# A three-layer diffusion block on one core: side work ahead of the main products, maxima of four rows, a divided exponential

## The chip, the cores and the metric

The kernel runs on one core of one Trainium2 chip. The metric is the device time of one execution in microseconds (us). Names of engines: PE is TensorE (PEld its weight loads), DVE is VectorE, ACT is ScalarE, POOL is GpSimd, SP is SyncE, which issues the DMAs.

## The reference

x is (4, 512, 288), one condition row per sample. Four steps follow one another. A rotation comes first; then three transformer layers with adaptive normalization, 16 heads of 18, and an MLP of 1152. Layer 2 normalizes q and k per head and uses the exact Gelu; layer 3 has four experts of which two are taken.

```python
U, _ = jnp.linalg.qr(P)                       # P: (288, 64)
R = expm(skew(silu(cond) @ W.T + b))          # (4, 64, 64)
x = x + ((x @ U) @ R - x @ U) @ U.T
for layer in (1, 2, 3):
    sh1, sc1, g1, sh2, sc2, g2 = split(silu(cond) @ W_ada + b_ada, 6)
    h = ln(x) * (1 + sc1) + sh1
    q, k, v = h @ W_qkv + b_qkv               # layer 2: q = ln(q), k = ln(k) per head
    x = x + g1 * (softmax(q k^T / sqrt(18)) v @ W_proj + b_proj)
    h = ln(x) * (1 + sc2) + sh2
    x = x + g2 * (gelu(h @ W1 + b1) @ W2 + b2)   # layer 3: sum over the two best of four experts,
                                                 # weights exp(logit - max) over their sum
```

## The kernel before, in words

Each engine has a program of its own, written out in Python; semaphores order them against each other.

**Factorization** (up to the first `phase_over`). The QR of P and the matrix exponential run side by side. A loop over D + LEAD = 67 columns makes the factor: on DVE `column(j)` (L1037 to L1057) takes the row that PE spread over the partitions (L1580, L1581), and updates `GT` (L1053), which the next spread reads. It also writes `RG` (L1057), from which POOL takes a power in `root_pair` (L863) and ACT a scaled row `G2` in `row_scale` (L1363); that row is used three columns later. Between the columns stand side jobs, placed by the table in `background_work()`: slots of columns, each with a kind. `exp` is a round of the exponential: PE does eight 64x64 products (L1626), ACT copies the result from PSUM (`exp_copy`, L1387), DVE adds a unit matrix (`add_unit`, L1063). There are 19 rounds, one in every second column. The 64 partitions of each `half` hold one sample. `high` (ACT, L1348) and `split` (DVE, `low_third`, L1071) divide the first layer's weights into a high part of type fp32r and the rest.

**Ticks.** After the factorization everything is ordered by one list, `TICKS`: opening ticks, then for each layer attention ticks (16 steps, four heads of one sample each, of eight ticks) and MLP ticks (two for each tile of 128 hidden columns by 512 tokens: 36 tiles in layers 1 and 2, 144 in layer 3). `items()` gives side work to ticks: `ln1`, `ln2` (transposition of normalized rows and scaling), `qk`, `tok`, `v`, `proj`, `max`, `gate`, `split` and others; `LAG` shifts it per engine. Each engine walks through the ticks, does the main work of the tick and its part of the side work. All side work of PE that ends in PSUM uses bank 7, so each waits for the evacuation of the one before (`misc_free`).

**Attention tick.** PE computes two score tiles in the key orientation (`key_scores`, L1729), two in the query orientation of two steps later (`query_scores`, L1711), and now and then `values` (L1743). ACT takes the exponentials (L1539), DVE the negated row maxima of the query orientation (L1127), which go to `negmax`. The kind `max` turns a step's maxima into rows: PE transposes `negmax` (L1833), ACT copies the result to `mrow` (L1498), and SP writes it by four DMAs as an additional row of `QK` (`place_max`, L754). The key scores of the step, one step later, use it.

**MLP tile.** In the even tick PE computes the hidden product of seven passes in fp32r (`hidden`, L1690) into bank 4, ACT takes Gelu (L1550), DVE divides it (L1316, L1318) into high and low parts. In the odd tick PE does twelve products of the tile before the last one (`back`, L1774). The next `hidden` waits for Gelu (`f_free`). Side work stands behind these on PE and ACT:

```python
if what == "m" and u == 1 and s >= 2:   # PE; on ACT: u == 0 and gelu_tile(l, s)
    back(l, s - 2)
for key in todo[tick]:
    work(*key)
```

In the expert layer the kind `gate` computes the logits (28 products, L1690 with Wg), DVE chooses (`choose`), POOL raises e to the logits (`gexp`, L963) and DVE weighs. At the end of each group of nine tiles DVE adds the result to the rows (`finish`, L1137 first), and the next group's first `back` waits for that.

## Time and profile before

| | us |
|---|---|
| three runs | 1898.47, 1909.26, 1914.87 |
| median | 1909.26 |
| the profiled execution, own time | 1909.26 |
| its span | 1906.8 |
| PE busy | 1743.5 (91%) |
| DVE busy | 1160.1 (61%) |
| ACT busy | 913.9 (48%) |
| POOL busy | 576.4 (30%) |
| mean granted TensorE clock | 0.956 of full speed |

The own time holds the span and some 2.5 us around it. Busy shares are means over stages with different limits: the factorization ends about 130 us after the start, layer 1's attention runs from about 194 to 420 us, its MLP to 600, layer 2 to 1110, layer 3's attention to 1385, and its MLP to the end.

### The profile page before, as it was taken

How to read it: one execution, taken by the hardware profiler on the slowest of the kernel's cores; microseconds unless marked ns; L12 is line 12 of the kernel's file. 1: busy time of each engine (PE TensorE's matmuls, PEld its weight loads, DVE VectorE, ACT ScalarE, POOL GpSimd, SP SyncE). 2: the span in 40 equal slices, each digit the busy share in tenths (PEclk: the TensorE clock that was granted, in tenths of full speed). 3: DMA queues.
4: the chain of work that ended last, by engine and by line, in shares of the span. 5: the costliest groups of instructions: out<-in, count | busy, mean ns of one | idle time of the engine just before them, and what ended most of it. 6: DMA issues, size and time to landing. Idle time of an engine off the chain costs nothing.

```text
span 1906.8 us, 27931 instructions
## 1 busy us (share of the span) xinstructions
PE 1743.5 (91%) x9838; PEld 1143.5 (60%) x9838; DVE 1160.1 (61%) x2573; ACT 913.9 (48%) x1635; POOL 576.4 (30%) x567
## 2 busy tenths in 40 slices
PE   6876899988997889988999999999899999999998
PEld 2443444433896634443378664443388899999997
DVE  7863777773555677767346667777335555555454
ACT  2323476667463477765645257666733322222221
POOL 4432122214654324331446232322423301101000
PEclk9999799999999889998899999999889899999999
DMA  7201333231001222323100223333110000100000
GB/s 243 79 2 62 105 103 96 85 111 48 11 1 52 90 88 69 107 74 97 48 11 11 78 79 109 90 96 114 29 38 19 19 25 20 44 10 29 1 26 25
DMA packets 65867, 116.49 MB, mean 61 GB/s; under 512 B 9444, under 2 KB 25236, under 8 KB 65440
## 3 DMA queue, kind: packets, MB, share of 16 engines
q1 hardware_dynamic: 65728, 114.71, 19.6%
q8 instruction: 79, 1.29, 0.3%
q14 instruction: 60, 0.48, 0.1%
HBM read 83.46 MB, written 30.73 MB: 60 GB/s over the span
## 4 chain that ended last, share of the span: by engine, by line
PE 69%; DVE 9%; ACT 7%; DMA 5%; issue 4%; POOL 3%; SPq 2%; DVEq 0%; ACTq 0%; POOLq 0%
PE ps L1690 25%; PE ps L1774 16%; PE ps L1743 8%; PE ps L1729 7%; PE ps L1838 6%; PE ps L1711 4%; DMA heads_t<-stage 2%; ACT Pr L1539 2%; PE ps L1814 1%; DVE negmax L1127 1%; ACT HQ L1514 1%; DVE GT L1053 1%; DMA QK<-heads_t 1%; ACT act L1513 1%; PE ps L1580 1%
## 5 line engine op out<-in xcount | busy, mean ns | idle before, releaser
L1127 DVE TENSOR_REDUCE negmax<-ps 128x1 f32<-128x512 f32 x768 | 488.3, 680 | 220.6 <-PE ps L1711 216.7
L1539 ACT ACTIVATE Pr<-ps 128x512 f32<-128x512 f32 x768 | 410.2, 602 | 207.8 <-PE ps L1729 207.7
L1550 ACT ACTIVATE g<-ps,b1col 128x512 f32<-128x512 f32 x216 | 148.5, 688 | 462.6 <-PE ps L1690 460.0
L1316 DVE CAST G<-g 128x512 fp32r<-128x512 f32 x216 | 124.9, 578 | 281.9 <-ACT g L1550 281.3
L1729 PE MATMUL ps<-QK 55*128 55x512 f32 x768 | 241.0, 513 | 39.4 <-ACT Pr L1539 29.7
L1774 PE MATMUL ps<-W2a,G 128*128 128x288 f32 x1728 | 263.6, 303 | 5.1 <-DVE rowt L1137 5.1
L1774 PEld LDWEIGHTS ps<-W2a,G 128*128 128x128 f32 x1728 | 248.2, 192 | 19.4 <-DVE G L1318 7.9
L1743 PE MATMUL ps<-Pr,V 128*32 128x512 f32 x1536 | 222.0, 652 | 0.0
L1729 PEld LDWEIGHTS ps<-QK 55*128 55x128 f32 x768 | 92.9, 191 | 205.5 <-ACT Pr L1539 109.4
L1711 PE MATMUL ps<-QK 54*128 54x512 f32 x768 | 194.8, 439 | 20.0 <-DMA QK<-HQ 9.2
L1318 DVE TENSOR_TENSOR G<-g,G 128x512 fp32r<-128x512 f32 x216 | 169.4, 784 | 7.4
L1690 PE MATMUL ps<-HQ,W1a 128*128 128x512 f32 (+1 forms) x504 | 137.6, 414 | 7.3 <-ACT g L1550 5.8
L922 POOL TENSOR_TENSOR stage<-act,stage 126x512 fp32r<-126x512 f32 (+1 forms) x60 | 77.2, 1287 | 205.9 <-ACT stage L1531 166.3
L1774 PEld LDWEIGHTS ps<-W2b,G 128*128 128x128 f32 x864 | 123.5, 188 | 6.3
L1774 PE MATMUL ps<-W2b,G 128*128 128x288 f32 x864 | 126.9, 296 | 0.0
L1838 PE MATMUL ps<-WP,oT 128*128 128x288 f32 x384 | 123.1, 451 | 0.1
L1711 PEld LDWEIGHTS ps<-QK 54*128 54x128 f32 x768 | 94.7, 195 | 45.5 <-DVE negmax L1127 23.2
L1690 PEld LDWEIGHTS ps<-HQ,W1a 128*128 128x128 f32 (+1 forms) x504 | 94.7, 197 | 30.2 <-ACT g L1550 9.7
L922 POOL TENSOR_TENSOR HQ<-act,HQ 128x512 fp32r<-128x512 f32 (+1 forms) x54 | 69.6, 1288 | 135.9 <-ACT HQ L1514 122.7
L1838 PEld LDWEIGHTS ps<-WP,oT 128*128 128x128 f32 x384 | 70.7, 201 | 65.0 <-issue 31.4
L1690 PEld LDWEIGHTS ps<-WQ,HQ 128*128 128x128 f32 (+1 forms) x560 | 80.6, 196 | 42.1 <-issue 14.0
L1690 PE MATMUL ps<-WQ,HQ 128*128 128x288 f32 (+1 forms) x560 | 98.1, 316 | 7.9 <-ACT stage L1531 3.3
(221 smaller groups left out, 2241.7 us busy)
## 6 DMA issues: line engine op xcount, KB each, us to landing
QK<-heads_t SPq DMA_DIRECT2D x192, 144.0 KB
heads_t<-stage SPq DMA_DIRECT2D x96, 252.0 KB
QK<-heads_t SPq DMA_DIRECT2D x192, 72.0 KB
raw<-in_w SPq DMA_DIRECT2D x18, 432.0 KB
raw<-in_w SPq DMA_DIRECT2D x12, 576.0 KB
WA<-in_ada_w SPq DMA_DIRECT2D x3, 1728.0 KB
heads_t<-stage SPq DMA_DIRECT2D x24, 144.0 KB
QK<-W1a SPq DMA_DIRECT2D x192, 2.0 KB
```

Of the source, the lines that this page charges most:

```text
L922: pool.tensor_tensor(lo, act32[rows, h % 2, :], hi.bitcast(F32), ALU.subtract).then_inc(low_done, 1)
L1127: dve.tensor_reduce(negmax[:, m % 2, h, t:t + 1], ps[:, row_bank(l, s, i), :], AX, ALU.max, negate=True).then_inc(a_free, 1)
L1316: dve.tensor_copy(G[:, n % 3, 0, :], g32[:, n % 2, :]).then_inc(g_hi, 1)
L1318: dve.tensor_tensor(G[:, n % 3, 1, :], g32[:, n % 2, :], G[:, n % 3, 0, :].bitcast(F32), ALU.subtract).then_inc(g_lo, 1)
L1539: act.activation(Pr[:, t % 2, 2 * half + pair, :], ps[:, (16 * s + u) % 3, :], ACT.Exp, scale=SCALE).then_inc(b_free, 1)
L1550: act.activation(g32[:, n % 2, :], ps[:, 4, :], ACT.Gelu if l == 1 else ACT.Gelu_apprx_tanh, bias=b1col[:, e, s % FT:s % FT + 1]).then_inc ...
L1690: ins = mm(o, lhs(w, h, rows[w]), rhs(w, h, rows[w]), start=p == 0, stop=p == 6)
L1711: mm(ps[:, row_bank(l, s, i), :], QK[r:r + QROW, g, 0, pair, 128 * t:128 * t + 128], QK[r:r + QROW, g, 1, pair, :], start=True, stop=True) ...
L1729: mm(ps[:, k % 3, :], QK[r:r + QROW + 1, g, 1, pair, 128 * t:128 * t + 128], QK[r:r + QROW + 1, g, 0, pair, :], start=True, stop=True).the ...
L1743: ins = mm(ps[32 * i:32 * i + 32, 6, :], V[:, s // 4 % 2, t, c:c + 32], Pr[:, t % 2, i, :], start=t == 0, stop=t == TT - 1)
L1774: ins = mm(ps[:, t, 0:C], G[:, n % 3, x, 128 * t:128 * t + 128], W2[e % 2][:, w, ft, :], start=ft == 0 and p == 0, stop=ft == FT - 1 and p ...
L1838: ins = mm(bank[:, 0:C], oT[:, (STEPS * l + 4 * i + g) % 5, 128 * k:128 * k + 128], WP[:, g, :], start=g == 0, stop=g == 3)
```

## The change

It does seven things.

1. On PE and ACT the side work of an MLP tick stands ahead of `back` and ahead of `gelu_tile`.
2. The maxima of a step are stored as [t, h] instead of [h, t]; four transpositions of 128x4 give four rows of 512, where one of 128x16 gave 16 rows of 128. ACT copies 4x512 instead of 16x128, and each of the four DMAs moves one row of 512.
3. The side jobs of the exponential are divided by halves of 64 partitions (`add_unit`, `exp_copy`, `skew_turn`, `skew_spread`), and the halves use PSUM banks 6 and 7 instead of bank 6 alone.
4. The low parts of the first layer's weights are computed by POOL in one instruction for each of the three pieces, in the loop of roots, instead of nine thirds on DVE.
5. In `column` the wait for the scaled row stands one instruction later.
6. The exponential of the gate is an Exp on ACT instead of a power on POOL.
7. The bias copy stands in slot 49 instead of 55.

```diff
-        mrow = W1[0][96:112, 4, 0:256].rearrange("p (z n) -> p z n", z=2)
+        mrow = W1[0][96:100, 4, 0:2 * N].rearrange("p (z n) -> p z n", z=2)
...
-        negmax = rest("negmax", [128, 2, 4, TT])
+        negmax = rest("negmax", [128, 2, TT, 4])
...
-                    sp.dma_start(QK[row:row + 1, s % 4, 0, i % 2, :].bitcast(F32).rearrange("o (t n) -> o t n", t=TT),
-                                 mrow[TT * i:TT * i + TT, m % 2, :].bitcast(F32)).then_inc(mrow_in[m % 2], 16)
+                    sp.dma_start(QK[row:row + 1, s % 4, 0, i % 2, :].bitcast(F32),
+                                 mrow[i:i + 1, m % 2, :].bitcast(F32)).then_inc(mrow_in[m % 2], 16)
...
             for j in range(D):
                 root_pair(j)
+                for slot, kind, *args in BACKGROUND:
+                    if kind == "split" and slot == j:
+                        low_weights(*args)
...
-                elif kind == "gexp":
-
-                    pool.wait_ge(logits, i + 1)
-                    pool.tensor_tensor(tmp4[:, 1, :, :], euler[:, :, :], tmp4[:, 0, :, :], ALU.pow).then_inc(cw_exp, 1)
-                    pool.wait_ge(cw_exp, i + 1)
...
-                if 0 <= t < D - 1:
-                    dve.wait_ge(g_scaled, t + 1)
                 dve.wait_ge(spread_done, j + 1)
                 dve.tensor_scalar(sh, alpha, 0.0, 0.5, ALU.is_ge, ALU.subtract).then_inc(dve_done, 1)
...
+                if t >= 0:
+                    dve.wait_ge(g_scaled, t + 1)
                 dve.wait_ge(dve_done, signed)
...
-                dve.wait_ge(exp_ev, r + 1)
-                dve.tensor_tensor(EM[:, r % 2].rearrange("p x b j -> p (x b) j"), EX[:, r % 2].rearrange("p x b j -> p (x b) j"),
-                                  one[:, :].unsqueeze(1).broadcast_to([128, 4, D]), ALU.add).then_inc(exp_add, 1)
+                for z in range(2):
+                    h = half(z)
+                    dve.wait_ge(exp_ev, 2 * r + z + 1)
+                    dve.tensor_tensor(EM[h, r % 2].rearrange("p x b j -> p (x b) j"), EX[h, r % 2].rearrange("p x b j -> p (x b) j"),
+                                      one[h, :].unsqueeze(1).broadcast_to([D, 4, D]), ALU.add).then_inc(exp_add, 1)
...
-                    if kind == "split" and slot == j:
-                        low_third(*args)
...
-                act.wait_ge(exp_mm, 2 * r + 2)
-                act.activation(EX[:, (r + 1) % 2].rearrange("p x b j -> p (x b j)"), ps[:, 6, 0:4 * D], ACT.Copy, scale=k).then_inc(exp_ev, 1)
+                for z in range(2):
+                    act.wait_ge(exp_mm, 2 * r + z + 1)
+                    act.activation(EX[half(z), (r + 1) % 2].rearrange("p x b j -> p (x b j)"), ps[half(z), 6 + z, 0:4 * D],
+                                   ACT.Copy, scale=k).then_inc(exp_ev, 1)
...
+                if kind == "gexp":
+                    act.wait_ge(logits, i + 1)
+                    act.activation(tmp4[:, 1, :, :], tmp4[:, 0, :, :], ACT.Exp).then_inc(cw_exp, 1)
+                    return
...
-                    act.activation(mrow[:, m % 2, :], bank[0:16, 0:128], ACT.Copy).then_inc(misc_free, 1)
+                    act.activation(mrow[:, m % 2, :], bank[0:4], ACT.Copy).then_inc(misc_free, 1)
...
+                for key in todo[tick]:
+                    work(*key)
                 if what == "m" and u == 0 and s < EXPERTS[l] * B * FT:
                     gelu_tile(l, s)
-                for key in todo[tick]:
-                    work(*key)
...
-                    ins = pe.transpose(bank[0:16, 0:128], negmax[:, (STEPS * l + i) % 2, :, :].rearrange("p h t -> p (h t)"), ident[:, :])
+                    for t in range(TT):
+                        ins = pe.transpose(bank[0:4, 128 * t:128 * t + 128], negmax[:, (STEPS * l + i) % 2, t, :], ident[:, :])
...
+                for key in todo[tick]:
+                    work(*key)
                 if what == "m" and u == 1 and s >= 2:
                     back(l, s - 2)
-                for key in todo[tick]:
-                    work(*key)
...
-    fixed += [(t, "high", n) for n, t in enumerate((27, 31, 45))] + [(t + 2 * k, "split", n, k) for n, t in enumerate((28, 34, 48)) for k in range(3)]
-    fixed += [(55, "bias", 0)]
+    fixed += [(t, "high", n) for n, t in enumerate((27, 31, 45))] + [(t, "split", n) for n, t in enumerate((28, 32, 46))]
+    fixed += [(49, "bias", 0)]
```

On POOL, the loop of roots in the factorization; roots is the power of `root_pair`, WQ the low part of the weights. Before:

```order
L853 COPY pick<-ident 32x4 x4
L855 TENSOR_TENSOR unit_125<-unit_129 128x64
L863 TENSOR_TENSOR roots<-RG,halves 64x2 x64
L876 TENSOR_TENSOR rootd<-roots,unit_125 64x64
L900 MEMSET HQ 2x512
```

And now:

```order
L852 TENSOR_TENSOR unit_124<-unit_128 128x64
L860 TENSOR_TENSOR roots<-RG,halves 64x2 x29
L868 TENSOR_TENSOR WQ<-raw,WQ 128x864
L860 TENSOR_TENSOR roots<-RG,halves 64x2 x4
L868 TENSOR_TENSOR WQ<-raw,WQ 128x864
L860 TENSOR_TENSOR roots<-RG,halves 64x2 x14
L868 TENSOR_TENSOR WQ<-raw,WQ 34x864
L860 TENSOR_TENSOR roots<-RG,halves 64x2 x17
L876 TENSOR_TENSOR rootd<-roots,unit_124 64x64
```

Three subtractions have moved from DVE into the chain of powers, behind the 29th, the 33rd and the 47th.

On PE, the first MLP tiles of layer 1: x7 with W1a is `hidden`, x12 with W2a is `back`, WP a projection, ident,xn the transpositions of `ln2`. Before:

```order
L1690 MATMUL ps<-HQ,W1a 128x512 x7
L1838 MATMUL ps<-WP,oT 128x288 x4
L1774 MATMUL ps<-W2a,G 128x288 x12
L1814 MATMUL ps<-ident,xn 128x128 x4
L1690 MATMUL ps<-HQ,W1a 128x512 x7
L1838 MATMUL ps<-WP,oT 128x288 x4
L1774 MATMUL ps<-W2a,G 128x288 x12
L1814 MATMUL ps<-ident,xn 128x128 x4
```

And now:

```order
L1682 MATMUL ps<-HQ,W1a 128x512 x7
L1831 MATMUL ps<-WP,oT 128x288 x4
L1806 MATMUL ps<-ident,xn 128x128 x4
L1766 MATMUL ps<-W2a,G 128x288 x12
L1682 MATMUL ps<-HQ,W1a 128x512 x7
L1831 MATMUL ps<-WP,oT 128x288 x4
L1806 MATMUL ps<-ident,xn 128x128 x4
L1766 MATMUL ps<-W2a,G 128x288 x12
```

The projection and the transpositions, which stood on both sides of `back`, now stand next to each other ahead of it.

On ACT, the second group of tiles of layer 3, first expert: g is Gelu, act and HQ_58 the two evacuations of `ln2`, tmp the gate's exponential, xn the scaled rows, W1b a weight copy. Before:

```order
L1550 ACTIVATE g_63<-ps,b1col 128x512 x6
L1348 ACTIVATE W1b<-raw 128x1152
L1550 ACTIVATE g_63<-ps,b1col 128x512 x2
L1435 ACTIVATE xn<-X,shift,rstd 128x288 x4
L1440 ACTIVATE xn<-xn 128x4x64
L1550 ACTIVATE g_63<-ps,b1col 128x512
L1513 ACTIVATE act_82<-ps,ada 128x512
L1514 ACTIVATE HQ_58<-ps,ada 128x512
L1348 ACTIVATE W1b<-raw 128x1152
L1550 ACTIVATE g_63<-ps,b1col 128x512
```

And now:

```order
L1542 ACTIVATE g_63<-ps,b1col 128x512 x5
L1482 ACT_TABLE_LOAD
L1482 ACTIVATE tmp_98<-tmp_98 128x16
L1333 ACTIVATE W1b<-raw 128x1152
L1542 ACT_TABLE_LOAD
L1542 ACTIVATE g_63<-ps,b1col 128x512 x2
L1423 ACTIVATE xn<-X,shift,rstd 128x288 x4
L1428 ACTIVATE xn<-xn 128x4x64
L1542 ACTIVATE g_63<-ps,b1col 128x512
L1505 ACTIVATE act_81<-ps,ada 128x512
L1506 ACTIVATE HQ_58<-ps,ada 128x512
L1333 ACTIVATE W1b<-raw 128x1152
```

One Gelu fewer stands ahead of each piece of side work: the weight copy, the scaled rows and the evacuations come before the Gelu of their tick, and two table loads enclose the gate's exponential.

## Rows read from the trace of the kernel before

**Rows 1.** Windows: length; busy PE, PEld, DVE, ACT, POOL; granted clock; DMA share, GB/s

```profile
194.00:420.00 226.00, 213.28 (x1135) 95.23 (x1139) 168.47 (x299) 146.10 (x279) 54.76 (x53) 0.95 0.33 100
420.00:600.00 180.00, 164.09 (x925) 121.53 (x917) 86.66 (x165) 100.45 (x165) 92.86 (x86) 0.97 0.10 29
195.00:219.00 24.00, 20.11 (x61) 9.82 (x60) 14.54 (x23) 8.12 (x14) 3.79 (x3) 0.52 0.31 94
```

**Rows 2.** Groups by line: busy us, mean ns of one, idle before them

```profile
L1530 ACT ACTIVATE act<-ps 126x512 f32<-126x512 f32 (+1 forms) x40 | 23.8, 596 | 32.4 <-PE ps L1690 24.1 <-DMA heads_t<-stage 4.7
...
L1266 DVE TENSOR_TENSOR ptmp<-ps,agate 128x288 f32<-128x288 f32 x48 | 22.0, 458 | 69.2 <-PE ps L1838 69.2
...
L871 POOL TENSOR_TENSOR WQ<-raw,WQ 128x864 fp32r<-128x864 f32 (+1 forms) x6 | 13.5, 2248 | 3.2 <-ACT WQ L1348 3.1
```

**Rows 3.** Timeline of DVE: start, length, line, tiles; two columns of the factorization

```profile
24.13 0.29 DVE L1053 SCALAR_TENSOR_TENSOR GT<-W,small,GT 128x64 f32<-128x64 f32 x1
...
25.98 0.28 DVE L1053 SCALAR_TENSOR_TENSOR GT<-W,small,GT 128x64 f32<-128x64 f32 x1
...
62.06 0.28 DVE L1053 SCALAR_TENSOR_TENSOR GT<-W,small,GT 128x64 f32<-128x64 f32 x1
...
62.59 0.43 DVE L1063 TENSOR_TENSOR EM<-EX,unit 128x256 f32<-128x256 f32 x1
...
62.93 0.15 DVE L1032 TENSOR_TENSOR small<-GT,under 128x1 f32<-128x1 f32 x1
...
63.91 0.28 DVE L1053 SCALAR_TENSOR_TENSOR GT<-W,small,GT 128x64 f32<-128x64 f32 x1
```

**Rows 4.** Timeline of layer 3's second group, and all instructions of line 1206

```profile
1449.10 2.67 POOL L871 TENSOR_TENSOR W1b<-raw,W1b 128x1152 fp32r<-128x1152 f32 x1 [7.24 <-ACT W1b L1348]
...
1449.52 2.29 DVE L1206 TENSOR_TENSOR cw<-tmp,top 128x16 f32<-128x16 f32 x1
...
L1206 DVE TENSOR_TENSOR cw<-tmp,top x4: 175/314/2289, 1404.4 to 1529.9; 128x16 f32<-128x16 f32 x4
```

**Rows 5.** Timeline of a tick with `max`, attention of layer 3

```profile
1218.95 0.28 PE L1833 MATMUL ps<-ident,negmax 128*16 128x128 f32 x1
...
1219.16 0.50 PE L1729 MATMUL ps<-QK 55*128 55x512 f32 x2
...
1219.26 0.27 ACT L1498 ACTIVATE W1a<-ps 16x128 fp32r<-16x128 f32 x1 [0.37 <-PE ps L1833]
...
1219.82 1.19 PE L1690 MATMUL ps<-WQ,HQ 128*128 128x288 f32 x7
```

**Rows 6.** Timeline of an MLP tile with `ln1` in its even tick

```profile
1111.66 0.60 PE L1814 MATMUL ps<-ident,xn 128*128 128x128 f32 x4
...
1111.87 0.69 ACT L1550 ACTIVATE g<-ps,b1col 128x512 f32<-128x512 f32 x1 [1.61 <-PE ps L1690]
...
1112.02 1.84 PE L1774 MATMUL ps<-W2a,G 128*128 128x288 f32 x12
...
1112.45 0.77 ACT L1513 ACTIVATE act<-ps,ada 128x512 f32<-128x512 f32 x1
...
1113.11 0.78 ACT L1514 ACTIVATE HQ<-ps,ada 128x512 fp32r<-128x512 f32 x1
...
1113.70 1.77 PE L1690 MATMUL ps<-HMq,W1a 128*128 128x512 f32 x7
```

**Rows 7.** Timeline of the first tiles of layer 3's MLP

```profile
1386.29 1.28 ACT L1550 ACT_TABLE_LOAD   x1 [1.94 <-PE ps L1690]
...
1387.58 0.69 ACT L1550 ACTIVATE g<-ps,b1col 128x512 f32<-128x512 f32 x1
...
1396.92 2.78 PE L1774 MATMUL ps<-W2a,G 128*128 128x288 f32 x12
```

**Rows 8.** Timeline of PE, first early scores of layer 1

```profile
197.61 1.39 PE L1711 MATMUL ps<-QK 54*128 54x512 f32 x2 [0.78 <-DVE negmax L1127]
```

**Rows 9.** Timeline of PE, first `back` of a group in layer 3

```profile
1442.17 2.07 PE L1774 MATMUL ps<-W2a,G 128*128 128x288 f32 x12 [2.38 <-DVE rowt L1137]
```

More of the change, by code:

```diff
@@ L283 @@
     "PE": dict(ym=0, l0=0, ln1=0, ln2=0, qk=0, tok=0, v=0, max=0, proj=0, gate=0, warm=0),
-    "ACT": dict(ym=0, scale=0, root=1, ln1=0, ln2=0, qk=0, tok=0, max=0, split=0, bias=0, wg=0),
+    "ACT": dict(ym=0, scale=0, root=1, ln1=0, ln2=0, qk=0, tok=0, max=0, split=0, bias=0, wg=0, gexp=0),
     "DVE": dict(add=0, inverse=0, stats1=0, stats2=0, mean1=0, mean2=0, v=0, proj=0, out=0, turn=0, warm=0, var=0, root=0, centre=0, fin=0,
                 gate=0, weigh=0),
-    "POOL": dict(gexp=0, mean1=1, mean2=1, ln1=1, ln2=1, qk=1, out=1, proj=1, tok=1, root=3, split=1, centre=1, fin=1, wg=1,
+    "POOL": dict(mean1=1, mean2=1, ln1=1, ln2=1, qk=1, out=1, proj=1, tok=1, root=3, split=1, centre=1, fin=1, wg=1,
                  ones=0, vones=0),
@@ L1082, in skew_turn @@
                 dve.wait_ge(up_ready, 1)
-                dve.scalar_tensor_tensor(out=Up[:, :, :].rearrange("p b j -> p (b j)"), in0=ps[:, 6, 0:2 * D], scalar=-1.0,
-                                         in1=Up[:, :, :].rearrange("p b j -> p (b j)"), op0=ALU.mult, op1=ALU.add).then_inc(skew_sum, 1)
+                for z in range(2):
+                    dve.scalar_tensor_tensor(out=Up[half(z)].rearrange("p b j -> p (b j)"), in0=ps[half(z), 6 + z, 0:2 * D], scalar=-1.0,
+                                             in1=Up[half(z)].rearrange("p b j -> p (b j)"), op0=ALU.mult, op1=ALU.add).then_inc(skew_sum, 1)
             for j in range(D + LEAD):
@@ L1370, in skew_spread @@
             def skew_spread():
-                act.wait_ge(skew_sum, 1)
+                act.wait_ge(skew_sum, 2)
                 sc = 2.0 ** -SQUARINGS
-                for i, x in enumerate((sc, -sc)):
-                    ins = act.activation(EX[:, 0, i], Up[:, :, :], ACT.Copy, scale=x / DEGREE)
-                ins.then_inc(exp_ev, 1)
+                for z in range(2):
+                    for i, x in enumerate((sc, -sc)):
+                        ins = act.activation(EX[half(z), 0, i], Up[half(z)], ACT.Copy, scale=x / DEGREE)
+                    ins.then_inc(exp_ev, 1)
                 for i, x in enumerate((sc, -sc)):
@@ L1385, in exp_copy @@
                 k = 1.0 / (DEGREE - 1 - r) if r < DEGREE - 1 else 1.0
[L1386 to L1387 removed]
+                for z in range(2):
+                    act.wait_ge(exp_mm, 2 * r + z + 1)
+                    act.activation(EX[half(z), (r + 1) % 2].rearrange("p x b j -> p (x b j)"), ps[half(z), 6 + z, 0:4 * D],
+                                   ACT.Copy, scale=k).then_inc(exp_ev, 1)
             def row_copy(l):
@@ L1611, in skew_transpose @@
                     for z in range(2):
-                        ins = mm(ps[half(z), 6, D * p:D * p + D], Up[half(z), p, :], unit[half(z), :], start=True, stop=True)
+                        ins = mm(ps[half(z), 6 + z, D * p:D * p + D], Up[half(z), p, :], unit[half(z), :], start=True, stop=True)
                 ins.then_inc(skew_t, 1)
@@ L1625, in exp_round @@
                             at = D * (2 * x + p)
-                            ins = mm(ps[h, 6, at:at + D], left, EM[h, r % 2, x, p, :], start=True, stop=True)
+                            ins = mm(ps[h, 6 + z, at:at + D], left, EM[h, r % 2, x, p, :], start=True, stop=True)
                             if (x, p) == (1, 1):
```

17 lines of the change are left out of this document (3 added, 14 removed).

## The prediction

> **What bounds the kernel now.** I read three views. First the windows by stage: in the first attention stage TensorE is busy 213 of 226 us and in the first dense stage 164 of 180 us [rows 1], while VectorE and ScalarE are busy at most three quarters. There TensorE sets the pace, and what is put on it, or makes it wait, is paid. Second the timeline of the factorization in the first 130 us, which has another bound: one chain of VectorE instructions and two small products per column. Third the timeline of single ticks in both stages, for the price of one moved instruction. The profiled execution took 1909.26 us with a span of 1906.8 us, and it is the median of the three runs; I add to 1909.3.
>
> **Factorization, 67 columns: +12 us.** A column takes 1.85 us, from one update of GT to the next, without a side instruction (24.13 to 25.98) and with the add of the exponential in it (62.06 to 63.91) [rows 3]. So one extra VectorE instruction just fits the gap in which VectorE waits for the spread products, and there is no gap left. The change makes two adds of 64 partitions out of each of the 19 adds. Length follows the 256 elements in a row, not the partitions, so each half costs what the whole costs: 62.59 to 62.93, 0.34 us, until the next instruction starts [rows 3]. 19 x 0.34 = 6.5 us on the chain; bounds 0 (if the gap has hidden room) and 19 x 0.43 = 8.2. The divided turn adds 0.2. The nine low thirds leave VectorE; they sat in columns of 1.85 to 1.98 us, so they give back 0.7 at most.
>
> They come back as three whole subtractions on GpSimd inside the loop of roots, 2.25 us each [rows 2]. A root has slack: it is used three columns later, 5.5 us, and needs only one short power and one short scale, so a delay of 2.25 us reaches nobody by way of the roots. But the trace shows another way. While GpSimd ran a 2.67 us subtraction from 1449.10, VectorE's product of 128x16, both inputs in SBUF, started at 1449.52 and ended as GpSimd did, 2.29 us long; its shortest case takes 0.175 us [rows 4]. The column chain has such instructions (the update of GT, the ratio before it). A subtraction starts behind the root of its column, which falls late in the next column, just ahead of the next update of GT. That update is then held for up to 2.1 us. Three of them: 6 us, bounds 0 and 6.8; I take 6, as the rows show a full block. Sum 6.5 + 0.2 - 0.7 + 6 = 12, bounds 2 and 15. By the Trainium skill (SBUF — State Buffer, Who interferes with whom) a VectorE instruction with two SBUF inputs contends with a GpSimd instruction that reads SBUF and the later one fully blocks; the trace agrees, with 2.29 us for 0.175 [rows 4]. By the same page's rule that at most one SBUF input does not contend, the instructions that read PSUM would pass, and the 6 us would fall where no two-input instruction stood in the way.
>
> The moved wait for the scaled row costs nothing: the scale of three columns back is long done. The bias copy moves with the third subtraction and stays far from its use.
>
> **Maxima, 48 steps: +20 us.** One transposition of 16 columns becomes four of 4 columns. A transposition streams 128 columns whatever it yields; four in a row take 0.36 us until the next product (1111.66 to 1112.02) [rows 6], so three more are 0.27 to 0.33. In an attention tick TensorE goes from values to the transposition to the scores without a pause (1218.95, 1219.16) [rows 5], so it pays. I count 42 of 48 steps, since some steps of the second layer wait for transfers: 42 x 0.33 = 14; bounds 8 and 16. Then ScalarE copies 512 elements a row instead of 128: 0.60 (the 126x512 copy) instead of 0.27 us [rows 2, 5]. In some 33 steps a product into the same bank is next after four scores. It starts 0.66 us after the transposition's end (1219.16 to 1219.82) [rows 5]; the copy would start 0.1 us after that end, take 0.6 and be seen 0.1 later, with the weight load behind it: 0.15 to 0.25 us late. 33 x 0.2 = 6; bounds 0 and 10. The DMAs keep their number and bytes, in one piece instead of four; a step is ahead of its use, so nothing. Sum 20, bounds 8 and 26.
>
> **The gate's exponential: +2 us.** The power leaves GpSimd, where nobody waited long; Exp comes to ScalarE among Gelus, with two table loads, four times. A table load is 1.28 us and starts after the wait of its instruction, and the activation follows it 0.01 us later (1386.29, 1387.58) [rows 7]. The load for Exp runs while TensorE works on the next tile. The load for Gelu comes after the hidden product is there: 0.1 + 1.28 + 0.69 + 0.07 = 2.1 us until its bank is free, where the back product in between covers 1.6. 4 x 0.5 = 2; bounds 0 and 8. By the Trainium skill (ScalarE: Activation LUTs, What ACT_TABLE_LOAD costs) a switch is 1283 ns plus a drain of some 1380 ns; by that each would be 1.4 us later and the term 7 to 8 us. The trace shows no such gap: 0.01 us [rows 7].
>
> **Side work ahead of the back product and of Gelu: +29 us.** A tile of the MLP is hidden product, back product of two tiles ago, and side work in either of two ticks. Before, side work of the even tick stood between hidden and back, that of the odd tick between back and the next hidden. Now both stand ahead of back, one right behind the other, and they share PSUM bank 7; and ScalarE does the even tick's evacuation before Gelu, for whose bank the next hidden product waits. Prices, from one tile [rows 6]: transpositions end about 1112.02, the two evacuations start at 1112.45 and 1113.11, 0.66 apart, the next hidden at 1113.70. Gelu takes 0.69, the back product 1.68 us.
> (a) An even normalization piece alone, 10 of them: two evacuations and Gelu after the transpositions, 0.1 + 0.66 + 0.66 + 0.69 + 0.07 = 2.2 us, against 1.6 of back product: 0.6 late. 6 us, and 2 more where a 1.16 us weight copy stands in the same tick: 8.
> (b) A piece with two ScalarE evacuations, followed at once by another product for bank 7: 0.1 + 0.66 + 0.78 + 0.1 = 1.6 us, 7 times: 11.
> (c) A projection, token or V product followed at once by another: 0.46 for the evacuation on VectorE [rows 2] and 0.15 for the two handovers, 0.6 us, 13 times: 8.
> (d) Two pairs of early scores one behind the other, with only two banks. Where they stand so now, in the first attention stage's start, TensorE waits 0.78 us for the maximum [rows 8]. 10 times 0.7: 7.
> (e) A gain: in the expert stage the gate's 28 products now come 1.6 us earlier, and so do the choice and the additions behind it on VectorE, for which TensorE waits 2.38 us [rows 9]. 3 x 1.6 = -5.
> Sum 8 + 11 + 8 + 7 - 5 = 29; bounds: -5 if all waits fall where TensorE waits anyway (it is idle 16 us in the first dense stage [rows 1]), and 45.
>
> **Sum.** 12 + 20 + 2 + 29 = 63, and 1909.3 + 63 = 1972 us.
>
> **Rivals.** (A) The reordering is absorbed. TensorE's idle time in the MLP stages takes up the new waits, and the stages end by the same transfers and additions as now. Then 12 + 20 + 2 = 34: 1943 us. For it: 16 of 180 us idle. Against it: in tiles with side work TensorE runs without gaps [rows 6]. (B) The clock. From 195 to 219 us, a stretch full of waits of 0.78 us, the granted clock was 0.52, half of full speed (1.2 GHz) nearly throughout [rows 1, 8], and a back product took 2.78 us (1396.92) for 1.84 at full clock [rows 6, 7]. With hidden alike, a tile costs 2 us more. The new waits are of this size. If 20 more tiles ran so: +40, 2012 us. (C) The other side, no slower: side work that starts one back product earlier starts the chains behind it earlier (query and key pieces to memory and back, the gate, the additions), and these, not TensorE, end each MLP window. If all idle time of three MLP stages, 3 x 16 us as in the first, were won back and none of (a) to (d) paid, the time is 1909 + 34 - 48 = 1895 us. It decides from 34 us of won time on; for it speaks the 2.38 us wait [rows 9], against it that early side work delays back, which the additions wait for.
>
> **How the numbers follow.** My forecast 0.60, A 0.20, B 0.12, C 0.08. The forecast's own range is 1945 to 1998. The range for 8 in 10 takes in A and the nearer part of B: 1934 to 2008. One per cent, 19 us, is about what a measurement can tell from no change. C gives 0.02 for faster and 0.06 for the same, A's low end 0.02 more for the same; slower 0.90.
>
> **What would show each step.** Columns with an add at 2.19 instead of 1.85 us, and three of about 4 us, with a stretched two-input instruction beside the subtraction on GpSimd. In attention, 0.5 us from the first transposition to the first score, and a bank 7 product that waits for the copy. Eight more table loads. In tiles with an even normalization piece 4.3 instead of 3.65 us. Wrong would be: columns unchanged, no stretched instruction, attention stages of the same length, or MLP stages that end no later.

## The result and the profile after

The changed kernel took 1971.0 us (median of 4 runs, 1962.3 to 1976.2) against 1903.9 for the kernel before beside it: 1.0343 times as long, 95% interval 1.0272 to 1.0414. The forecast was 1972.

The page of the profiled execution (own time 1970.8 us):

```profile
span 1969.0 us, 28260 instructions
...
PE 1757.8 (89%) x9982; PEld 1142.4 (58%) x9982; DVE 1187.5 (60%) x2584; ACT 946.6 (48%) x1668; POOL 564.5 (29%) x565
```

TensorE is busy 14 us longer and the span is 62 us longer: most of the loss is waiting. From marks in both timelines (last update of GT, first transposition of maxima, starts of Gelu, and the next layer's first product of `values` as the end of an MLP) the 62.3 us fall on the stages so: factorization +16.6, opening -3.7, attention +8.3, +3.6 and +5.7, MLP of layers 1 and 2 +13.4 and +8.1, layer 3's MLP +6.5 in its first 36 tiles and +3.6 in the other 108. By the same marks layer 1's attention lies between 195 and 473 us in the kernel before, and its MLP between 473 and 659; the windows of [rows 1], 194 to 420 and 420 to 600, cut through both. The windows between the marks, columns as in [rows 1], two of before, then two of now:

```profile
195.00:473.00 278.00, 260.61 (x1364) 113.57 (x1363) 188.18 (x337) 184.77 (x349) 78.90 (x72) 0.95 0.30 91
473.00:659.00 186.00, 167.93 (x958) 140.88 (x961) 111.37 (x202) 86.31 (x135) 93.47 (x86) 0.96 0.13 38
...
208.00:494.00 286.00, 267.76 (x1412) 116.54 (x1410) 189.33 (x337) 189.76 (x348) 78.91 (x72) 0.93 0.30 88
494.00:694.00 200.00, 173.01 (x964) 142.70 (x968) 113.00 (x202) 86.20 (x136) 92.03 (x86) 0.96 0.12 35
```

In attention PE is busy 7.2 us more of 8 us more: it does more work. In the MLP it is busy 5.1 us more of 14: it waits, 27 us where it was 18.

**Columns.** DVE's timeline, a column with an add (GT to GT, as [rows 3]):

```profile
48.49 0.28 DVE L1046 SCALAR_TENSOR_TENSOR GT<-W,small,GT 128x64 f32<-128x64 f32 x1
...
49.02 0.87 DVE L1058 TENSOR_TENSOR EM<-EX,unit 64x256 f32<-64x256 f32 x2
49.92 0.16 DVE L1025 TENSOR_TENSOR small<-GT,under 128x1 f32<-128x1 f32 x1
...
50.97 0.29 DVE L1046 SCALAR_TENSOR_TENSOR GT<-W,small,GT 128x64 f32<-128x64 f32 x1
```

The column takes 2.48 us (2.46 or 2.47 in most; before 1.85). The two halves hold the engine for 0.90 us, from 49.02 to 49.92, where the one add held it for 0.34 [rows 3]. And a column with a subtraction on POOL, DVE and POOL together:

```profile
63.90 0.28 DVE L1046 SCALAR_TENSOR_TENSOR GT<-W,small,GT 128x64 f32<-128x64 f32 x1
...
65.31 2.00 POOL L868 TENSOR_TENSOR WQ<-raw,WQ 128x864 fp32r<-128x864 f32 x1
...
65.55 1.77 DVE L1044 TENSOR_TENSOR small<-small 128x1 f32<-128x1 f32 x1
67.36 0.28 DVE L1046 SCALAR_TENSOR_TENSOR GT<-W,small,GT 128x64 f32<-128x64 f32 x1
```

Both engines end together, at 67.31 and 67.32. A product of one element per partition, 0.16 us in other columns, takes 1.77: the column is 3.46 us long, 1.6 more. There are three.

**Attention tick with `max`, layer 3** (PE and ACT, as [rows 5]):

```profile
1335.82 0.60 PE L1826 MATMUL ps<-ident,negmax 128*4 128x128 f32 x4
1336.35 0.50 PE L1721 MATMUL ps<-QK 55*128 55x512 f32 x2
1336.46 0.58 ACT L1490 ACTIVATE W1a<-ps 4x512 fp32r<-4x512 f32 x1 [0.69 <-PE ps L1826]
...
1337.10 1.19 PE L1682 MATMUL ps<-WQ,HQ 128*128 128x288 f32 x7
```

Transposition to score is 0.53 us (before 0.21), and the product for bank 7 starts 0.75 us after the score (before 0.66). From one step's transposition to the next it is 0.34 us longer on average over the 15 gaps between the steps of layer 1, and 0.37 us over the last 14 of layer 3.

**MLP tiles.** A projection piece followed by a normalization piece, layer 1 (bank 7 both times):

```profile
511.40 0.66 PE L1806 MATMUL ps<-ident,xn 128*128 128x128 f32 x4 [0.62 <-DVE ptmp L1251]
...
515.11 2.10 PE L1831 MATMUL ps<-WP,oT 128*128 128x288 f32 x8
...
517.83 0.66 PE L1806 MATMUL ps<-ident,xn 128*128 128x128 f32 x4 [0.62 <-DVE ptmp L1251]
```

The wait for the evacuation on DVE is 0.62 us; such tiles take 6.43 us for 5.85. A lone normalization piece in an even tick, layer 3 (as [rows 6]):

```profile
1518.24 0.60 PE L1806 MATMUL ps<-ident,xn 128*128 128x128 f32 x4
1518.60 1.83 PE L1766 MATMUL ps<-W2a,G 128*128 128x288 f32 x12
1518.94 0.78 ACT L1505 ACTIVATE act<-ps,ada 128x512 f32<-128x512 f32 x1 [2.48 <-PE ps L1806]
...
1519.62 0.77 ACT L1506 ACTIVATE HQ<-ps,ada 128x512 fp32r<-128x512 f32 x1
1520.28 0.69 ACT L1542 ACTIVATE g<-ps,b1col 128x512 f32<-128x512 f32 x1
...
1521.02 1.89 PE L1682 MATMUL ps<-HMv,W1a 128*128 128x512 f32 x7 [0.60 <-ACT g L1542]
```

Gelu stands behind both evacuations, and the hidden product waits 0.60 us for it. From hidden product to hidden product such a tile takes 4.51 us, where it was 3.65: 0.86 us, more than the wait alone. Two tiles earlier something waits longer, which I had not put in the sum:

```profile
1507.66 2.18 ACT L1423 ACTIVATE xn<-X,shift,rstd 128x288 f32<-128x288 f32 x4 [3.68 <-POOL shift L890]
...
1510.19 0.67 ACT L1542 ACTIVATE g<-ps,b1col 128x512 f32<-128x512 f32 x1
...
1510.92 1.91 PE L1682 MATMUL ps<-HMv,W1a 128*128 128x512 f32 x7 [2.59 <-ACT g L1542]
```

The scaled rows of the normalization now stand ahead of Gelu, and they wait 3.68 us for their statistics on POOL. Gelu waits with them, and the hidden product 2.59 us for Gelu.

**The gate.** A group of nine expert tiles ends, PE and ACT (as [rows 9]):

```profile
1487.44 3.18 PE L1682 MATMUL ps<-Wg,HMv 128*128 128x4 f32 x28
...
1490.49 1.83 PE L1766 MATMUL ps<-W2a,G 128*128 128x288 f32 x12
...
1494.68 1.82 PE L1766 MATMUL ps<-W2a,G 128*128 128x288 f32 x12 [0.73 <-DVE rowt L1122]
...
1496.33 1.78 PE L1682 MATMUL ps<-HMv,W1a 128*128 128x512 f32 x7
...
1497.28 1.28 ACT L1542 ACT_TABLE_LOAD   x1
...
1498.57 0.69 ACT L1542 ACTIVATE g<-ps,b1col 128x512 f32<-128x512 f32 x1
```

The gate's products come ahead of the back product, and the wait of the group's first back product falls from 2.38 [rows 9] to 0.73 us.

### The profile page after: what moved, and what is told of

Read it like the earlier page. It is cut to its first block, busy times and chain, and to the rows that moved or that the text cites. A ratio compares the mean times of both kernels' runs of the same rounds, so it can differ in the third digit from the quotient of the medians.

```text
span 1969.0 us, 28260 instructions
## 1 busy us (share of the span) xinstructions
PE 1757.8 (89%) x9982; PEld 1142.4 (58%) x9982; DVE 1187.5 (60%) x2584; ACT 946.6 (48%) x1668; POOL 564.5 (29%) x565
## 4 chain that ended last, share of the span: by engine, by line
PE 67%; DVE 11%; ACT 10%; issue 5%; DMA 4%; SPq 2%; POOL 2%; DVEq 0%; ACTq 0%; POOLq 0%
PE ps L1682 24%; PE ps L1766 14%; PE ps L1735 7%; PE ps L1721 7%; PE ps L1831 6%; PE ps L1703 4%; ACT Pr L1531 3%; DMA heads_t<-stage 2%; PE ps L1806 2%; ACT xn L1423 1%; DVE X L1130 1%; DVE negmax L1112 1%; ACT HQ L1506 1%; PE ps L1572 1%; PE ps L1826 1%
## 5 line engine op out<-in xcount | busy, mean ns | idle before, releaser
L1766 PEld LDWEIGHTS ps<-W2a,G 128*128 128x128 f32 x1728 | 246.6, 193 | 20.6 <-DVE G L1303 10.5
L1682 PE MATMUL ps<-HQ,W1a 128*128 128x512 f32 (+1 forms) x504 | 135.4, 409 | 12.8 <-ACT g L1542 11.4
L1682 PEld LDWEIGHTS ps<-HQ,W1a 128*128 128x128 f32 (+1 forms) x504 | 93.7, 195 | 36.2 <-ACT g L1542 16.4
L1682 PE MATMUL ps<-WQ,HQ 128*128 128x288 f32 (+1 forms) x560 | 96.8, 313 | 14.9 <-ACT HMq L1506 4.8
```

What stands on the lines that cost most here:

```text
L1682: ins = mm(o, lhs(w, h, rows[w]), rhs(w, h, rows[w]), start=p == 0, stop=p == 6)
L1766: ins = mm(ps[:, t, 0:C], G[:, n % 3, x, 128 * t:128 * t + 128], W2[e % 2][:, w, ft, :], start=ft == 0 and p == 0, stop=ft == FT - 1 and p ...
```

## The experiments

All are the kernel before with one edit; the ratio is to the kernel before on the same chip. Stage differences are between single profiles: they are steady within 0.5 us in the factorization, and in the last 108 tiles, but in the attention stages even an edit of something else moved them by up to 7 us each, and all three together by anything from 11 us less to 4 us more. Layer 3's MLP has two beginnings that no single edit decides: in the profiles of before, of the changed kernel and of some others the first 13 us have a mean granted clock of 0.74 (0.87 in one) and the first tiles are long (6.9 and 4.2 us in before), and in seven others the clock there is 1.00 and these two tiles take 4.75 and 3.2 us. Four of these seven have an edit that touches nothing in this stage, and its first 36 tiles are 3.4 to 4.6 us shorter than before's: so much of a gain there is not the edit's, and a loss there is larger by as much.

**Both orders, each alone.** `e1_order` has change 1 of the list on both engines, `e2_order_pe` on PE alone, `e3_order_act` on ACT alone. The edit on PE, that on ACT moves the same loop ahead of `gelu_tile`:

```diff
+                for key in todo[tick]:
+                    work(*key)
                 if what == "m" and u == 1 and s >= 2:
                     back(l, s - 2)
-                for key in todo[tick]:
-                    work(*key)
```

> The kernel before with one edit: side work of an MLP tick stands ahead of the back product on TensorE and ahead of Gelu on ScalarE. Theory 1 (the reordering makes TensorE wait by itself): some 30 us slower than before, three fifths of it in the first two dense stages; projection tiles 6.4 instead of 5.85 us, tiles with an even normalization piece 4.5 instead of 3.65. Theory 2 (the MLP stages are longer only because the other edits, the table loads above all, disturb them): under 8 us slower.

> The kernel before with the new order on TensorE alone; Gelu still stands ahead of ScalarE's side work. Theory 1 (two prices, bank 7 on TensorE and Gelu behind evacuations on ScalarE): projection tiles 6.4 us, but tiles with a lone even normalization piece stay at 3.65 us; some 15 to 20 us slower in all. Theory 2 (one price, all of it from ScalarE's order): within 5 us of before.

> The kernel before with the new order on ScalarE alone. Theory 1: projection tiles stay at 5.85 us, tiles with a lone even normalization piece go to about 4.5; 10 to 15 us slower in all, and this and the TensorE order together add up to the whole reordering. Theory 2 (ScalarE has more than half its time free, so its order is hidden behind the back product): within 3 us of before.

Measured: both 1935.5 us, ratio 1.0184 (1.0135 to 1.0233), 35 us. PE alone 1.0062 (1.0032 to 1.0093), 12 us. ACT alone 1.0104 (1.0057 to 1.0151), 20 us. By stage in the profiles, between the marks given above: PE's order adds 10.9 and 9.3 us in the MLPs of layers 1 and 2; ACT's adds 3.4 and 3.1 there, 3.4 in the first 36 tiles of layer 3 (with the short beginning, so some 7 to 8 in truth), and 3.6 in the last 108 tiles. In the two full expert groups of layer 3 (Gelu 82 to 91 and 91 to 100) they have opposite signs: before 40.4 and 40.9 us, PE's order 39.1 and 38.5, ACT's order 44.6 and 44.4, the whole change 43.9 and 43.6. So the reordering is not absorbed, and the two engines' parts add (12 + 20 against 35, within the intervals).

The tiles bear out the forecast of who pays for what. With PE's order alone projection tiles go from 5.85 to 6.43 us and lone normalization tiles stay at 3.65; with ACT's order alone the first stay and the second go to 4.51. The late scaled rows are ACT's too: in the two full expert groups their tile takes 6.09 and 6.33 us with ACT's order for 3.2, and no more than 3.9 with PE's. PE's idle time in the MLPs of layers 1 and 2 and in the first 36 tiles of layer 3, by what ended it, in us (times in brackets), the letters being those of the prediction:

| PE waits for | before | PE's order | ACT's order | both | whole change |
|---|---|---|---|---|---|
| (a) Gelu, before a hidden product | 6.1 (7) | 5.9 (6) | 19.8 (19) | 17.1 (17) | 18.4 (18) |
| (b) an evacuation on ACT | 3.4 (3) | 11.8 (10) | 2.8 (2) | 11.4 (10) | 11.6 (11) |
| (c) an evacuation on DVE | 0 | 6.9 (12) | 0 | 6.9 (12) | 6.9 (12) |
| (d) a maximum, before early scores | 4.0 (3) | 7.9 (12) | 3.4 (3) | 8.7 (12) | 8.1 (12) |
| (e) DVE's additions, before `back` | 5.1 (5) | 0.8 (1) | 6.1 (4) | 0 | 1.5 (2) |
| all idle time | 36.2 | 48.9 | 46.1 | 58.5 | 62.4 |

For (b) these are the q, k, v products of layer 1's MLP stage, in the kernel before and with PE's order:

```profile
L1690 PE MATMUL ps<-WQ,HQ 128*128 128x288 f32 (+1 forms) x119 | 20.4, 312 | 0.5 <-ACT HMq L1514 0.3
...
L1690 PE MATMUL ps<-WQ,HQ 128*128 128x288 f32 (+1 forms) x119 | 20.2, 310 | 7.3 <-ACT HMq L1514 5.0 <-DVE V L1257 1.2 <-ACT QN L1505 1.1
```

**The maxima.** `e4_max` has change 2.

```diff
-                    ins = pe.transpose(bank[0:16, 0:128], negmax[...].rearrange("p h t -> p (h t)"), ident[:, :])
+                    for t in range(TT):
+                        ins = pe.transpose(bank[0:4, 128 * t:128 * t + 128], negmax[:, (STEPS * l + i) % 2, t, :], ident[:, :])
```

> The kernel before with four transpositions of 128x4, a copy of 4x512 and rows of 512 for the maxima. Theory 1 (TensorE pays the transpositions alone, 48 x 0.33): 14 to 18 us slower, all in the attention stages, and the product into bank 7 behind the copy starts no later than the scores allow. Theory 2 (the copy's 0.33 us more is on the path too, as forecast): 20 to 26 us. Theory 3 (attention waits for other things anyway): under 6 us.

Measured 1912.6 us, ratio 1.0054 (1.0027 to 1.0080): 5 to 15 us, about 10. The forecast's 20 lies above the interval. The stages of single profiles don't settle it: the attention stages together are 17.6 us longer with the whole change and only 1.1 with this edit alone, and other edits spread there as told above. The single steps do. From the third step of layer 1 on, ten gaps in a row between two steps' transpositions are 0.17 to 0.44 us longer, 0.33 on average, here and in the changed kernel alike, and in none of the other eleven runs does one of them differ from before by more than 0.05. 42 x 0.33 = 14 is within the interval, and as the transpositions alone account for 0.32 us of a step, nothing of the 6 us for the copy is seen.

**The divided adds.** `e5_halves` has change 3; `e6_halves_onewait` the same, with one wait for both copies ahead of the two adds.

```diff
-                dve.wait_ge(exp_ev, r + 1)
-                dve.tensor_tensor(EM[:, r % 2]..., EX[:, r % 2]..., one[:, :]...).then_inc(exp_add, 1)
+                for z in range(2):
+                    h = half(z)
+                    dve.wait_ge(exp_ev, 2 * r + z + 1)      # in e6: one wait for 2 * r + 2, ahead of the loop
+                    dve.tensor_tensor(EM[h, r % 2]..., EX[h, r % 2]..., one[h, :]...).then_inc(exp_add, 1)
```

> The kernel before with the exponential's side jobs divided by halves of 64 partitions, each add with a wait of its own. Theory 1 (an add whose own wait stands ahead of it can't start before the add in front of it has ended, nor what follows overlap it): 19 columns of about 2.4 instead of 1.85 us, 10 us more in the factorization. Theory 2 (two adds of 0.34 us each, as forecast): columns of 2.19 us, 6.5 us more.

> As the kernel with halves, but both waits stand ahead of the first add, and the second add has none. Theory 1 (the wait between the adds keeps them from overlapping): the adds start 0.34 us apart and a column with adds takes 2.2 to 2.3 us, some 2 us less in the factorization than with two waits. Theory 2 (a half of 64 partitions costs 0.43 us whatever waits stand there): the same columns as with two waits.

Measured: ratios 1.0064 (1.0026 to 1.0101) and 1.0050 (1.0016 to 1.0084). Columns with an add take 2.40 us in both, 0.55 more than before, and the last update of GT comes 10.5 and 10.4 us later (139.81 and 139.71 for 129.27). So the wait between the two adds costs nothing: without it they hold DVE just as long (48.61 to 49.52 in `e6_halves_onewait`). DVE in `e5_halves`:

```profile
48.73 0.87 DVE L1065 TENSOR_TENSOR EM<-EX,unit 64x256 f32<-64x256 f32 x2
49.63 0.16 DVE L1032 TENSOR_TENSOR small<-GT,under 128x1 f32<-128x1 f32 x1
```

That left open why a second add costs 0.55 and not 0.34 us. Two more runs ask whether it is the count or the cut. `e9_add_twice` issues the whole add twice, `e10_add_by_x` cuts it along the row and leaves it on all 128 partitions.

```diff
+                for k in range(2):      # e9: the first into the half of EM that is not read then
+                    dve.tensor_tensor(EM[:, (r + 1 - k) % 2]..., EX[:, r % 2]..., one...).then_inc(exp_add, 1)
...
+                for x in range(2):      # e10: 128 elements each
+                    dve.tensor_tensor(EM[:, r % 2, x], EX[:, r % 2, x], one...).then_inc(exp_add, 1)
```

> The kernel before, with each of the 19 adds of the exponential issued twice over all 128 partitions (the first copy goes into the other half of EM, which nobody reads then; the products wait for both). The two halves of the earlier run lengthened a column by 0.55 us, where 0.34 had been forecast for one extra instruction of 256 elements. Theory 1 (an extra add of 256 elements costs 0.34 us, and the rest comes from the change of partitions between neighbours): columns with an add take 2.15 to 2.22 us, and the last update of GT comes 6 to 7 us later. Theory 2 (any extra add costs this much, because the gap of the column ends in the semaphore round trip that the second add pushes): columns of 2.40 us as with the halves, last update of GT 10 us later. If the columns stay under 2.0 us, both are wrong.

> The kernel before, with each of the 19 adds cut in two along the row: two adds of 128 elements over all 128 partitions. Theory 1 (length follows the elements in a row, and neighbours with the same partitions follow one another without a gap): two adds of some 0.17 to 0.25 us each in place of one of 0.34, columns of 1.85 to 1.95 us, the last update of GT under 2 us later. Theory 2 (a second instruction costs a fixed 0.2 us or more whatever its size): columns of 2.0 to 2.2 us, 4 to 7 us in all. That a split over partitions costs 0.55 and one along the row much less would show that the way the add was cut is what costs.

Measured, by the profile alone, as the times are single (1900.1 and 1905.4): 2.16 to 2.18 us with the add issued twice, last update of GT 5.7 us later; 1.89 to 1.91 us with the cut along the row, 0.7 us later. DVE with the add issued twice:

```profile
48.07 0.76 DVE L1064 TENSOR_TENSOR EM<-EX,unit 128x256 f32<-128x256 f32 x2
48.75 0.15 DVE L1032 TENSOR_TENSOR small<-GT,under 128x1 f32<-128x1 f32 x1
```

and with the cut along the row:

```profile
47.82 0.49 DVE L1064 TENSOR_TENSOR EM<-EX,unit 128x128 f32<-128x128 f32 x2
48.24 0.15 DVE L1032 TENSOR_TENSOR small<-GT,under 128x1 f32<-128x1 f32 x1
```

Until the next instruction starts, one add holds the engine 0.34 us, two whole ones 0.68, two halves by partitions 0.90, two halves by elements 0.42. The cut by partitions, with no more elements in all than the one add has, costs 0.22 us more than doubling the work. Theory 1 of both runs held in the columns (the last update of GT, 5.7 us later with the add twice, fell just short of its 6 to 7): neighbours on the same partitions overlap by some 0.09 us (0.43 long, next start after 0.34), and behind a half add there is no overlap. That it is the change of partitions, and not the 64 partitions by themselves, no run here separates: two adds on the same 64 were not tried. By the Trainium skill (VectorE: DVE Perf Modes, Two Vector instructions with no wait between them) an instruction whose input or output starts in another group of 32 partitions than the last one's is held until all earlier ones have ended; the trace agrees, with 0.90 us for two of 0.43.

**Subtractions on POOL.** `e7_pool_split` has change 4 and the bias slot.

```diff
             for j in range(D):
                 root_pair(j)
+                for slot, kind, *args in BACKGROUND:
+                    if kind == "split" and slot == j:
+                        low_weights(*args)
```

> The kernel before with the three subtractions on GpSimd in the loop of roots instead of nine thirds on VectorE. Theory 1 (a VectorE instruction with two inputs in SBUF stands still while GpSimd subtracts): three columns of about 3.4 us, each with one instruction stretched to 1.7 us that ends as GpSimd does; 4.8 us more in the factorization less the 0.7 us of the thirds. Theory 2 (the roots come too late): the stretched time stands ahead of the instruction that reads the roots, as idle time, two or three columns later. Theory 3: no column changes.

Measured 1.0028 (0.9999 to 1.0057). The profile settles what the time cannot: three columns of 3.46 us with a one-element product of 1.77 us in each, last update of GT 3.9 us later.

**The gate's exponential.** `e8_gexp` has change 6.

> The kernel before with the gate's exponential as an Exp on ScalarE. Theory 1 (a table load of 1.28 us each way, hidden but for half a us): 2 us slower or less, eight more loads, each followed at once by its activation. Theory 2 (the load delays Gelu and the load's price is paid in full): 4 x 1.5 = 6 us and more. In the first 36 tiles of the expert stage only.

Measured 1.0018 (0.9986 to 1.0051), no difference that can be told, and the first 36 tiles of layer 3 take 161.5 us in both profiles. The reason stands in its own trace: the load of Gelu's table starts as soon as the gate's exponential is done, and Gelu waits for the hidden product (ended at 1432.91) and not for the load.

```profile
1427.87 1.28 ACT L1547 ACT_TABLE_LOAD   x1
1432.95 0.69 ACT L1547 ACTIVATE g<-ps,b1col 128x512 f32<-128x512 f32 x1 [3.80 <-PE ps L1687]
```

In three of the four places Gelu comes 0.04 us behind its product; in the fourth it is 1.9 us late, where the stage has no loss by it. The load did not wait for its instruction's operand, as in [rows 7] it did. The kernel before had shown this too, with a load 3.1 us ahead of the end of the product (589.22):

```profile
586.13 1.28 ACT L1550 ACT_TABLE_LOAD   x1
589.25 0.69 ACT L1550 ACTIVATE g<-ps,b1col 128x512 f32<-128x512 f32 x1 [1.84 <-PE ps L1690]
```

In the whole change, where the weight copy stands between the two, the load of the gate's rows above starts at 1497.28, 0.8 us before the product's end (1496.33 + 1.78), and Gelu is 0.46 us late by it.

**The gate's products alone ahead of the back product.** `e11_gate_first`, on PE only:

```diff
+                for key in todo[tick]:
+                    if key[0] == "gate":
+                        work(*key)
                 if what == "m" and u == 1 and s >= 2:
                     back(l, s - 2)
                 for key in todo[tick]:
-                    work(*key)
+                    if key[0] != "gate":
+                        work(*key)
```

> The kernel before, with one thing of the new order alone: on TensorE the 28 products of the gate go ahead of the back product of their tick, and all other side work stays behind it. Theory 1 (the new order gains only where the gate's products come one back product earlier, by 2.8 us in each of three groups where VectorE's choice is waited for): 3 to 9 us less, ratio 0.9955 to 0.999, in the stages of the expert layer, and nothing elsewhere. Theory 2 (the gain is lost again, since the group ends with a later transfer or addition): within 2 us of the kernel before. Slower would be a surprise.

Measured 1894.6 us for 1902.7 (12 and 17 runs), ratio 0.9954 (0.9929 to 0.9979): 4 to 14 us faster than the kernel before, and the fastest version of the study. PE, one group:

```profile
1426.44 3.48 PE L1690 MATMUL ps<-Wg,HMv 128*128 128x4 f32 x28
1429.78 3.09 PE L1774 MATMUL ps<-W2a,G 128*128 128x288 f32 x12
1432.71 1.79 PE L1690 MATMUL ps<-HMv,W1a 128*128 128x512 f32 x7
1434.35 1.75 PE L1774 MATMUL ps<-W2a,G 128*128 128x288 f32 x12
```

No product here waits, where the same place of before has 2.38 us [rows 9]. Two tiles took 13.7, 14.9 and 14.9 us in the three groups before; they take 11.1 in each now. Some of it goes back in the tiles behind, so that the first 36 tiles are 10.5 us shorter, of which 3.4 to 4.6 come with the other beginning of the stage told of above: 6 to 7 us are left for the gate. PE's wait for DVE's additions, line (e) of the table, is 0.7 us here for 5.1.

**The weight copies alone ahead of Gelu.** `e12_copy_first`, on ACT only, asks what made the last 108 tiles longer.

```diff
+                if what == "m":
+                    for key in todo[tick]:
+                        if key[0] == "split":
+                            work(*key)
                 if what == "m" and u == 0 and s < EXPERTS[l] * B * FT:
                     gelu_tile(l, s)
```

> The kernel before, with one thing of the new order alone: on ScalarE the copies of the streamed weights to the matmul's type (20 of 0.9 us in the even ticks of the dense stages, 18 of them in the expert layer) go ahead of Gelu in their tick; all other side work stays behind Gelu. Theory 1 (such a copy waits for its transfer or for the last use of its weights, and holds Gelu and with it the next hidden product by up to 0.8 us; this is the 3.6 us that the ScalarE order lost in the last 108 tiles, where it moves nothing else): 3 to 10 us more, ratio 1.001 to 1.005, half of it in the last 108 tiles. Theory 2 (Gelu has the back product of 1.6 us as cover, 0.9 + 0.7 + 0.1 just fits, and the late tiles are longer for another reason): within 1 us of before in every stage.

Measured 1.0010 (0.9983 to 1.0037), not to be told from no change. The last 108 tiles are 3.7 us longer in the profile, the size that theory 1 named, but not by its mechanism:

```profile
1695.68 1.16 ACT L1348 ACTIVATE W1b<-raw 128x1152 fp32r<-128x1152 f32 x1
...
1696.63 4.23 DVE L1145 SCALAR_TENSOR_TENSOR X<-rowt,cw,X 128x288 f32<-128x288 f32 x4
1696.98 2.71 POOL L871 TENSOR_TENSOR W1b<-raw,W1b 128x1152 fp32r<-128x1152 f32 x1 [46.58 <-ACT W1b L1348]
...
1698.31 0.69 ACT L1550 ACTIVATE g<-ps,b1col 128x512 f32<-128x512 f32 x1 [1.48 <-PE ps L1695]
...
1702.10 1.85 PE L1779 MATMUL ps<-W2a,G 128*128 128x288 f32 x12 [0.57 <-DVE G L1318]
```

Gelu is on time (1698.31). But the copy comes a tile earlier than it did, and with it POOL's subtraction, which now starts beside the four additions to X on DVE. They take 4.23 us, where before they took 1.81; the division of g into G behind them is late, and the back product waits. All instructions of that line, shortest, median and longest in ns, here and in the kernel before:

```profile
L1145 DVE SCALAR_TENSOR_TENSOR X<-rowt,cw,X x64: 504/515/2937, 1442.1 to 1898.8; 128x288 f32<-128x288 f32 x64
...
L1145 DVE SCALAR_TENSOR_TENSOR X<-rowt,cw,X x64: 510/514/519, 1444.5 to 1902.8; 128x288 f32<-128x288 f32 x64
```

It happens in six of the later groups here, with ACT's order alone, with both orders and in the changed kernel (which has two more in the first 36 tiles, and both orders three), and in none in any run that leaves ACT's order as it was. The first 36 tiles are 6.7 us shorter in this profile, 2 to 3 more than the other beginning brings, which may be why the ratio shows nothing. It is what [rows 4] show, at another place: I used it for the factorization and did not look where else POOL's work would be shifted.

## Why the prediction came out right, and where its steps did not

- **What bounds the kernel** held: a chain on DVE in the factorization, PE's pace elsewhere. The windows of [rows 1] are not the stages they were taken for, but between the right marks PE is idle 18 of 186 us in layer 1's MLP and 17 of 278 in its attention, and the reading stays.
- **Factorization, +12: 16.6.** Forecast columns with an add 2.19, measured 2.47. The step "each half costs what the whole costs, 0.34 us" failed: the elements are right (0.43 long each), but the halves do not overlap with their neighbours, which makes 0.55 (10.5 us in `e5_halves`, above the bound of 8.2). The moved wait was forecast at nothing; in columns with an add the step from sign to divisor is 0.26 us, and 0.19 in `e5_halves`, which leaves the wait where it was: 0.07 x 19 = 1.3 us, though no run moved the wait alone. The turn cost 0.5, not 0.2. The three blocks on POOL cost 1.6 each, 4.8 for 6: the mechanism was right, but what stood still was the ratio's product, not the update of GT that was named first, and the block is the rest of a subtraction of 2.00 us, of which 0.24 were over when DVE's product started.
- **Opening, nothing: -3.7.** It stood in no term. In the other profiles this stage is between 4.2 us shorter and 2.0 longer than in before's, whatever the edit, so it is put down to no part of the change.
- **Maxima, +20.** Four transpositions instead of one cost what was said (0.53 - 0.21 = 0.32 us). The step that failed is the copy's 6 us: the product for bank 7 comes 0.09 us later, not 0.2, and a whole step is 0.33 longer, which is the transpositions alone. The edit alone cost 10 (5 to 15). In the profile of the whole change attention is longer by 17.6.
- **Gate's exponential, +2: within 2**, at most a little. The term was small for another reason than was given: it had Gelu's table load wait for the hidden product, as the first load of a layer does [rows 7], and the loads here do not. By the figure of the Trainium skill (ScalarE: Activation LUTs, What ACT_TABLE_LOAD costs) that the prediction quoted the term would be 7 to 8 us; no drain is seen, Gelu starts at 1498.57, 0.01 us after the load's end.
- **Side work ahead, +29: 32 in the MLP stages (with the 2 of the exponential), 35 (26 to 44) by the edit alone.** The sum is right; its terms, read from the table of waits, are partly right. (c) held: 0.6 us per piece, 12 waits for 13, 7 us for 8. (e) held: 4 to 5 us for 5. (b) is 7 waits more, as forecast, but 8 us for 11; (d) is 9 more for 10, of 0.4 to 0.5 us instead of 0.7, 4 to 5 us for 7. (a) is the term that was too small: 11 to 14 us for 8, in 10 to 12 more waits for 10. Its single wait is the forecast 0.60, but the tile takes 0.86 more, and the scaled rows that now stand ahead of Gelu, up to 2.6 us where statistics are not ready, had been put at nothing. So had the weight copies that shift POOL's subtractions beside DVE's additions (3.6 us). So ScalarE's order costs 20 (11 to 29), where (a) alone, 8, had been put down for it; and TensorE's costs 12 (6 to 18), where (b) to (e) made 21.
- **Rival A** (absorbed, 34 in all) is out: the order alone costs 35, and PE's idle time in the MLP stages goes from 36.2 to 58.5 us by it. **Rival B** is out: the mean granted clock is 0.953 for 0.956. **Rival C** (no slower) is out too: its mechanism exists at one place, the gate, and is worth 4 to 14 us there, not the 34 from which it decides.

That the time came out within 1 us of the forecast is in part luck, as errors of both signs met: the factorization was put 5 us too low, the opening 4 too high, attention 2 to 10 too high, TensorE's order too high and ScalarE's too low. The edits one by one give 1.84 + 0.54 + 0.64 + 0.28 + 0.18 = 3.48% against 3.43% for the whole. With the intervals of the six ratios a joint effect of up to about 1%, 20 us, could hide in that agreement; the profiles narrow it, as the MLP stages are 33.2 us longer with both orders alone and 31.6 with the whole change.

## What to carry to other kernels

Moving side work ahead of an engine's main instruction is good only where somebody waits for that very piece (here the gate), and costs wherever the piece itself can wait for something: look at each kind's own wait before moving it. Follow a moved instruction to the engines it feeds, for their shifted work may come to run beside something that it holds up. And on VectorE do not cut an instruction by partitions; cut it along the row if it has to be cut.

## What was not expected of the hardware

- Two VectorE adds of 64 partitions hold the engine for 0.90 us, two of 128 partitions with twice the elements in all for 0.68.
- A table load is not always held by the wait of the activation behind it. Of 21 loads in the kernel before and 29 in the changed one, three in each waited for a product, each at the first Gelu of a layer's MLP (1386.29 in [rows 7]); the others, but for the kernel's very first, started 0.02 us after the instruction ahead of them on ACT, the one at 1497.28 being 0.8 us before the product's end. Why they differ was not tried.
- A cast with one input in SBUF also stretched beside POOL's subtraction: in the changed kernel `G<-g` took 2.77 us from 1516.49, where POOL ran 2.65 us from 1516.33; the median of these casts is 0.43 us. It is not the change's doing: in the kernel before one took 2.53 us from 519.00, beside 2.68 us of POOL from 518.57.
